# Contracting the score products of 16 heads over half the array's rows

### Which function is being tuned?

```python
# layer 0: 16 heads of 16 features
Q = Q * cos + _rotate_half(Q) * sin          # K likewise
scores = jnp.einsum('bhqd,bhkd->bhqk', Q, K) / scale
attn = jax.nn.softmax(jnp.where(causal, scores, -jnp.inf), axis=-1)
out = jnp.einsum('bhqk,bhkd->bhqd', attn, V)
# layer 1: 16 heads of 16 features
attn = jnp.einsum('bqhd,bkhd->bhqk', q, k) ** 2
attn = jnp.where(mask, attn, 0.0)
o = jnp.einsum('bhqk,bkhd->bqhd', attn, v)
z = jnp.sum(attn, axis=-1)
```

### What does the change do?

The score products and the products for the maxima read only the 64 rows of their head, from Q and from the keys. The tensors, the zeros in them, the mask product, the order of the steps, the banks and all waits stay.

```diff
             def max_products(L, b, st):
                 _, g, i, j = st
-                pair, keys = 2 * g + j // 2, K[j % 2]
+                pair, rows = 2 * g + j // 2, slice(STK * (j % 2), STK * (j % 2) + STK)
...
-                    ins = pe.matmul(PS[:, to, 0:w], Q[:, pair, i * P:(i + 1) * P], keys[:, pair, c0:c0 + w],
+                    ins = pe.matmul(PS[:, to, 0:w], Q[rows, pair, i * P:(i + 1) * P], K[j % 2][rows, pair, c0:c0 + w],
                                     start=True, stop=not last, skip_group_check=True)
...
                     elif st[0] == "st":
...
-                        pair, keys = 2 * g + j // 2, K[j % 2]
+                        pair, rows = 2 * g + j // 2, slice(STK * (j % 2), STK * (j % 2) + STK)
...
-                            ins = pe.matmul(PS[:, to, lo - 512 * c:512], keys[:, pair, k * P:(k + 1) * P], Q[:, pair, lo:hi],
+                            ins = pe.matmul(PS[:, to, lo - 512 * c:512], K[j % 2][rows, pair, k * P:(k + 1) * P], Q[rows, pair, lo:hi],
                                             start=True, stop=True)
```

### What did one profiled run look like?

How to read it: one execution, slowest core, us unless ns; L and a number is a source line. 1 busy time by engine, 2 the same in 40 slices (tenths; PEclk the granted TensorE clock), 3 DMA queues, 4 the chain that set the end, 5 groups by cost and what they waited for, 6 DMA issues and landing times.

```text
span 2364.4 us, 32232 instructions
## 1 busy us (share of the span) xinstructions
PE 1959.0 (83%) x10874; PEld 1489.6 (63%) x10874; DVE 1521.5 (64%) x3321; ACT 816.3 (35%) x1507; POOL 696.5 (29%) x957
## 2 busy tenths in 40 slices
PE   4799779984388888887078878869999999999998
PEld 3554565443388888886064454347877887887886
DVE  7776277636276677765765564577767667667667
ACT  2355443543255455553455455531011001001000
POOL 5222431223644444443533352331100110010110
PEclk8899899995698888988589998979999999999999
DMA  5000000001444444442200000010000000000001
GB/s 177 1 3 3 1 1 3 2 16 56 159 148 148 166 162 150 142 156 100 62 1 1 1 1 1 7 43 27 27 18 18 27 23 13 27 27 10 27 18 36
DMA packets 79550, 118.85 MB, mean 50 GB/s; under 512 B 6037, under 2 KB 60951, under 8 KB 79449
## 3 DMA queue, kind: packets, MB, share of 16 engines
q1 hardware_dynamic: 76376, 109.19, 13.9%
q0 software_dynamic: 3072, 8.39, 1.0%
HBM read 98.95 MB, written 18.61 MB: 50 GB/s over the span
## 4 chain that ended last, share of the span: by engine, by line
PE 61%; DVE 20%; issue 7%; ACT 7%; POOL 3%; DMA 1%; DVEq 0%; ACTq 0%; SPq 0%; POOLq 0%
PE PS L1579 40%; PE PS L1709 6%; PE PS L1696 6%; DVE HL L1414 5%; PE PS L1616 4%; DVE MP L1223 3%; ACT PR L939 2%; PE PS L1667 2%; POOL slot_in L789 1%; ACT KA L911 1%; ACT H L980 1%; DVE AC L1513 1%; DVE GG L1410 1%; PE PS L1590 1%; DMA ON<-slot_out,IX 1%
## 5 line engine op out<-in xcount | busy, mean ns | idle before, releaser
L1513 DVE SCALAR_TENSOR_TENSOR AC<-PS,WP,AC 128x256 f32<-128x256 f32 x896 | 392.8, 479 | 204.8 <-PE PS L1579 199.6
L1579 PE MATMUL PS<-EH,XH 128*128 128x512 f32 x1024 | 410.3, 401 | 0.4
L1579 PE MATMUL PS<-EH,XL 128*128 128x512 f32 x1024 | 404.6, 395 | 0.0
L1579 PE MATMUL PS<-EL,XH 128*128 128x512 f32 x1024 | 404.4, 395 | 0.0
L939 ACT ACTIVATE PR<-PS 128x1024 f32<-128x1024 f32 (+4 forms) x448 | 269.3, 654 | 234.6 <-PE PS L1696 232.4
L827 POOL TENSOR_TENSOR EL<-ER,EH 128x1024 fp32r<-128x1024 f32 x32 | 77.4, 2418 | 639.0 <-ACT EH L1044 639.0
L772 POOL TENSOR_SCALAR_AFFINE_SELECT PR<-PR 128x128 f32<-128x128 f32 x512 | 147.3, 292 | 393.5 <-ACT PR L939 321.1
L1223 DVE TENSOR_REDUCE MP<-PS 128x1 f32<-128x512 f32 (+3 forms) x384 | 198.0, 552 | 74.9 <-PE PS L1620 50.1
L1579 PEld LDWEIGHTS PS<-EH,XH 128*128 128x128 f32 x1024 | 193.1, 189 | 45.5 <-DVE AC L1513 2.1
L1579 PEld LDWEIGHTS PS<-EH,XL 128*128 128x128 f32 x1024 | 192.9, 188 | 45.6
L1579 PEld LDWEIGHTS PS<-EL,XH 128*128 128x128 f32 x1024 | 193.2, 189 | 42.4
(11 more groups left out here) (258 smaller groups left out, 3836.7 us busy)
## 6 DMA issues: line engine op xcount, KB each, us to landing
R<-in_w SPq DMA_DIRECT2D x46, 896.0 KB, 5.7
RW<-in_w SPq DMA_DIRECT2D x23, 896.0 KB, 6.9
ER<-in_ew SPq DMA_DIRECT2D x64, 256.0 KB, 2.9
slot_in<-OT SPq DMA_DIRECT2D x23, 256.0 KB, 7.5
XT<-slot_in SPq DMA_DIRECT2D x23, 256.0 KB, 2.8
slot_out<-YO SPq DMA_DIRECT2D x23, 256.0 KB, 2.2
X<-in_x SPq DMA_DIRECT2D x1, 2048.0 KB, 11.1
out_x<-OUT_T SPq DMA_DIRECT2D x16, 128.0 KB, 1.7
```

What stands on the lines that cost most here:

```text
L1513: dve.scalar_tensor_tensor(out=acc, in0=PS[:, 2 + t % 4, e * D:(e + 1) * D], scalar=weights[:, t, e:e + 1], in1=acc, op0=ALU.mult, op1=ALU ...
L1579: ins = pe.matmul(out_, a, w, start=first and n == 0, stop=last and n == len(pairs) - 1, skip_group_check=True)
```

### How long did it take before?

| what | us |
| --- | --- |
| median of 3 runs | 2367.43 |
| span of the profiled execution | 2364.4 |
| TensorE matmul busy | 1959.0 (83%) |
| TensorE weight loads busy | 1489.6 (63%) |
| VectorE busy | 1521.5 (64%) |
| ScalarE busy | 816.3 (35%) |
| GpSimd busy | 696.5 (29%) |

### What did the forecast say?

TensorE was taken to bound the attention; +65 us for mask-product switches, about +5 for the projection, -20 and -20 for overlap came together to +30 us, 2397 us, range 2340 to 2445.

### What happened to the run time?

New time over old: 1.0611, so slower.

The change made the kernel slower: 2508.80 us, the median of 4 runs (2507.64 to 2514.79), against 2366.05 us for the kernel before in the same session. The ratio is 1.0611, with a 95% interval of 1.0596 to 1.0626, or some 143 us.

A forecast was written before the change was run, and what follows sets the result against it.

The forecast's parts named there:

- TensorE bounds the stretch: Attention quarters weaving maxima into score products: TensorE busy 37.36 of 39.00 us; in a last quarter 16.37 of 18.00 us.
- A shorter contraction by itself saves nothing: Score and maxima products: a matmul of 512 columns takes 427 ns whether 64 or 128 rows carry numbers.
- The mask product needs two switches, at 0.2 us each, +65 us: Layer 0's attention: 162 mask products behind the lead, both batches, each with an array shape switch before and behind it.
- The projection adds about 5 us: Projection: about +5 us, added to the +65 us for shape switches around the mask products.
- The overlap of the two halves gives back 20 and 20 us: Neighbours in different halves overlap: -20 us in half of 162 mask steps, -20 us over ten quarters without mask products.
- Layer 1 and the last quarters gain: No mask product there, but the fourth head waits for ScalarE to free banks: ten quarters give 2 us each, -20.
- The strongest way to the other side: Switches between full-width shapes cost nearly nothing, overlap saves 40 to 50 us: 2320 to 2330 us; faster by over 0.2%: 0.33.
- Slower rather than faster: Whole kernel: together +30 us, 2397 us, with 0.60 for slower by over 0.2%.

### Why was the prediction right in direction and wrong in size?

Three kinds of product matter here: the score products; the maxima products, which compute the same numbers a quarter of heads earlier for the softmax; and the mask product behind each maxima step, which the change left at 128 rows.

The main cause of the outcome is the granted TensorE clock. In layer 0's second quarter of heads it was 1.00 before the change and 0.62 after it, and the quarter went from 40.0 to 59.6 us; the products with V, which the change leaves alone, took 931 ns in place of 594. 131 of the 141 us that the profiled span grew lie in layer 0's attention. Two things in the change cost the time, and runs separated them.

The first is the number of rows fed. A kernel that contracts the score and maxima products, in the same order and columns, over 65 rows, still in the full-height array and with no shape switch at the mask product, took 2467.72 us, 103 us over the kernel before, at a clock of 0.73 in that quarter. A kernel at 64 rows with every product in the upper half, so that nothing overlaps, took 2489.47 us, 125 us over. With the even heads in the upper and the odd in the lower half, and the mask product at 64 rows too, it was 2433.42 us, 67 us over. In the first two of these the odd heads repeat their even neighbours' data; the third has the true data of every head, and leaves out the mask of half of each block's queries in the maxima. The 67 us are what is left after the gain of the overlap.

The second is the pair of shape switches around each mask product. With full 128-row score and maxima products and only the mask product at 64 rows, the kernel took 2415.09 us, 49 us over before. The clock stayed at 1.00 in its second quarters; some 32 of the 49 us are the switches themselves (512 at 62 ns, an estimate), and the rest I put down to a clock that rose later at the start of each batch's attention. Rows with the overlap (67) and switches alone (49) make 116 us; together, in the change itself, they make 143, so 27 us come from having both.

Point by point:

- *TensorE bounds the stretch.* Right: its busy time grew by 144 us and the span by 141; VectorE and ScalarE did the same work in the same time, 5 and 4 us more.
- *A shorter contraction by itself saves nothing.* Right as far as it went. The step that failed is what it left out: it takes the clock of 1.00 as given. It was in the rows that the forecast used, and nothing in the sum let it move. Half the rows cost 103 to 125 us by the clock before any overlap gave something back.
- *The mask product needs two switches, at 0.2 us each, +65 us.* The switches are real, but the size was off: at full clock, 64 of them in a quarter cost 3.95 us (43.95 against 40.00), 62 ns each, a third of the estimate. The 0.24 us of idle ahead of the weight loads of the products with V was read as the price of a switch; as I read it now, much of such a gap is the tail of the product before it. The kernel before bears this out: the forecast took the mask product's load to follow at once, but in 87 places it waited as well, 17.0 us in all, with no switch.
- *The projection adds about 5 us.* Too small, and by the clock again: with the mask product's switches alone, projection and first quarter together took 22.2 us more in batch 0 and 20.6 us more in batch 1. The 162 switches in each account for about 10 us (at 62 ns, an estimate). TensorE was at 0.50 in both kernels when the maxima products ahead of the first scores began, and was back at 1.00 at about 122 us before, but only near 150 us with the switches alone.
- *The overlap of the two halves gives back 20 and 20 us.* The mechanism is right: two score products of neighbouring heads start 10 ns apart. Its size at full clock was not measured. With all products put in one half the kernel was 125 us over before, with both halves in use 67, but the 58 us between them hold a difference in the clock too (0.57 against 0.88 in a third quarter); where the clocks were close, both halves saved 2.5 us a quarter.
- *Layer 1 and the last quarters gain.* Wrong: layer 1's three later quarters took 76.0 us before and 80.4 us after in the first batch, at a clock of 0.91 in place of 1.00 in the first of them, and layer 0's last quarters went from 22.15 and 23.74 us to 24.77 and 24.83. Layer 1 has no mask products; the changed kernel with the mask product at 64 rows too has the same 0.91 there, and with the score products back at 128 rows that quarter is at 1.00 and 26.2 us again, so it is the score products' rows that cost there.
- *The strongest way to the other side, that a switch costs nearly nothing and the overlap wins 40 to 50 us.* A switch was cheap (62 ns), two products did overlap, and the time did not follow, since neither was the main cause.
- *Slower rather than faster.* Right, but by luck in part: with 62 ns for a switch the forecast's own sum has +20 in place of +65 us and comes to 15 us faster. What made the kernel slower, the clock, was not in it.

That a change of the tiling mode drains TensorE is stated by the Trainium skill ("TensorEngine Tiling (Array Packing)", Tiling Modes, Key Properties). The traces agree: with only the mask product at 64 rows, a score product starts 0.15 us behind it where it started 0.04 us behind before. The Trainium skill has the clock set by how busy the engine has been recently ("TensorE: Matmul & The Clock Gate", Part 1, What's actually happening). The traces here qualify that: by the matmul rows TensorE was busy 38.04 of 40.00 us at a clock of 1.00 before the change, and 58.52 of 59.00 us at 0.62 after it, so busy time as the profile counts it does not tell the two apart.

What stays open: the runs change the number of rows fed at two points, 128 and 64 or 65. Which of the operands' rows matter, and what a number between would do, was not tried. Nor were the odd heads given their neighbours' data over 128 rows, so a part of that data in the two runs that use it is not excluded. The zeros don't help to lower it: before the change half of the rows of every key operand were zeros, and the clock was 1.00. The switches' effect on the clock ahead of and in the first quarter is seen in both batches, but whether the gaps themselves or the stretched order of work delay the rise is not separated.

### What carries over to other kernels?

Rows of zeros that fill the array can be worth their place. Where TensorE bounds a stretch at full clock and its work is small products in a mixed order, fewer rows per product saved no time here and cost the clock of everything around, the untouched products too; compare the granted clock of that stretch before counting cycles. If halves are to be packed, keep every product between them in the same shape, and measure the overlap against the clock: here the kernel with both halves in use was still 67 us over, where all products in one half cost 125 us.

### What did the runs show of the hardware that was not expected?

- With the same columns and order in the full-height array, 65 rows in place of 128 took the granted clock of a quarter from 1.00 to 0.73 (2467.72 against 2364.76 us in all), although half of the 128 rows had held zeros in one operand. (The odd heads' data was their even neighbours' in this run.)
- A switch between the 64-row and the 128-row shape cost 62 ns net at full clock. The idle time shown ahead of the weight load (0.22 us) overstates it, and shows up without any switch too (17.0 us in 87 places before).
- The price of a switch can be in the clock: 49 us for 256 mask products with two switches each is 95 ns a switch, and most of it fell ahead of and in the first quarters, where TensorE stayed at 0.50 for about 28 us longer in batch 0.
- Products of fixed shape are a gauge of the clock: the 48 products of 512 columns with V in one quarter took 594 ns each at a clock of 1.00, 931 ns at 0.62.
